# Routed experts in blocks of 512 rows and then of 128 rows, in place of blocks of 256 rows

## The diff under test

The rows of an expert are now padded to a multiple of 128. The dispatch makes two tables, each with the expert and the first column of every block: one of blocks of 512 rows (four tiles of 128), one of blocks of 128 rows for the up to three tiles that an expert has left. Stage e walks all long blocks and then all short blocks through the same buffers. Every block splits its weights as before. The column of a block is no longer worked out from its number: POOL and ACT read it from the table. PSUM's banks are used by half of a block in the long run and by block in the short run, and in a long block the third and fourth add go into the same two copies as the first and second.

```diff
-RB = 256
-RT = RB // P
+LONG = 4
+TILES = TOK * TOPK // P + EXPERTS - 1
+NCOL = TILES + 2 * LONG + 1
...
+            do(dve.tensor_scalar(parts_i[:, 0, :], cnti[:, :], LONG.bit_length() - 1, None, ALU.logical_shift_right))
+            do(dve.tensor_scalar(parts_i[:, 1, :], cnti[:, :], LONG - 1, None, ALU.bitwise_and))
...
+class Run:
+    def __init__(self, sem, tag, tiles, table, used_at, least, most, prev=None):
+        self.tiles, self.rows = tiles, tiles * P
+        self.fills = max(1, tiles * DC // 4)
+        self.halves = HID // P * self.rows // 512 or 1
...
+        long = Run(sem, "long", LONG, 0, 0, MIN_LONG, MAX_LONG)
+        short = Run(sem, "short", 1, 4 * P, 2, MIN_SHORT, MAX_SHORT, long)
...
+        def column(eng, run, b):
+            return eng.value_load(blk[0:1, bass.ds(b + (run.table + 2 * P), 1)], min_val=0, max_val=NCOL - run.tiles)
...
+            def gather(run, b, s):
+                free(pool, held, run, lambda r: r.t_filled, lambda r: r.fills, b, lasts)
+                col = column(pool, run, b)
+                pool.tensor_copy(ix[s][:, 0:run.tiles], ids[:, bass.ds(col, run.tiles), 0]).then_inc(run.ix_ready, 1)
+                hold(pool, run.ix_ready, b + 1, passed)
+                for i in range(run.tiles):
                     pool.indirect_dma_start(xg[s][:, i, :], None, t["xn"],
                                             bass.IndirectOffsetOnAxis(ap=ix[s][:, i:i + 1], axis=0))\
-                        .then_inc(gathered[s], 16)
+                        .then_inc(run.gathered[s], 16)
+
+            def landed(run, b, s, i):
+                if run is short:
+                    if isinstance(b, int) and b < 2:
+                        hold(pool, long.added[s], over(long, lasts[long], 32, 0), passed)
+                    else:
+                        hold(pool, short.added[s], (b - s) * 8, passed)
+                elif not isinstance(b, int) or b or i > 1:
+                    hold(pool, long.added[i % 2], b * 32 + i // 2 * 16, passed)
+
+            def add_rows(run, b, s):
+                hold(pool, run.y_emptied, (b + 1) * run.tiles, passed)
...
+                col = column(pool, run, b)
+                pool.tensor_copy(ox[s][:, 0:run.tiles], ids[:, bass.ds(col, run.tiles), 0]).then_inc(run.ox_ready, 1)
+                hold(pool, run.ox_ready, b + 1, passed)
+                for i in range(run.tiles):
+                    if run is long:
+                        landed(run, b, s, i)
+                    a = i % 2 if run is long else s
+                    pool.indirect_dma_start(t[f"base{a}"], bass.IndirectOffsetOnAxis(ap=ox[s][:, i:i + 1], axis=0),
+                                            rows[s][:, i, :], None, compute_op=ALU.add).then_inc(run.added[a], 16)
...
+            def gate_up(run, b, s, kind, i):
...
+                for h in ((i,) if run is long else range(HC)):
+                    out = dst[bank(run, i, s)][:, 0:512] if run is long else dst[s][:, h * P:(h + 1) * P]
+                    for k in range(DC):
+                        w0, x0 = (kind * DC + k) * HID + h * P, k * run.rows
+                        for n, (w, x) in enumerate(((wgu_hi, xT_hi), (wgu_hi, xT_lo), (wgu_lo, xT_hi))):
+                            last = pe.matmul(out, w[s][:, w0:w0 + P], x[s][:, x0:x0 + run.rows],
+                                             start=k == 0 and n == 0, stop=k == DC - 1 and n == 2)
+                last.then_inc(filled, 1)
...
+            def one(run, now, following, earlier):
+                b, s, turn = now
+                for n in range(2 * run.halves):
+                    if following and n < following[0].fills:
+                        transposes(*following, n)
+                    gate_up(run, b, s, n // run.halves, n % run.halves)
+                if earlier:
+                    down(*earlier)
```

More of the change, by code:

```diff
@@ L666, in stage_b @@
         onesf = sb("onesf", [P, EXPERTS])
[L667 to L671, removed]
+        bidx = sb("bidx", [P, 2])
+        bcmp = tmp[0][:, 0:2, :]
+        bsum = sb("bsum", [P, 4, 2])
+        table = sb("table", [P, 4, 2], I32)
+        lastp = sb("lastp", [P, 4], I32)
+        parts_i = sb("parts_i", [P, 2, EXPERTS], I32)
+        n_long, n_short, to_long, to_short = (slot[:, i, :] for i in range(4))
         ps_s = [ps(f"ps_s{r}", [P, 512]) for r in range(2)]
@@ new lines, in _ @@
+            do(dve.tensor_reduce(bsum[:, 2, :], bcmp, AX, ALU.add))
+            do(dve.tensor_tensor(n_short, to_short, n_short, ALU.subtract))
+            do(dve.tensor_tensor(bcmp, spread(n_short), ahead, ALU.is_le))
+            do(dve.tensor_tensor(bcmp, bcmp, spread(n_long), ALU.mult))
+            do(dve.tensor_reduce(bsum[:, 3, :], bcmp, AX, ALU.add))
+            do(dve.scalar_tensor_tensor(bsum[:, 3, :], bsum[:, 3, :], float(LONG), bidx[:, :], ALU.mult, ALU.add))
+            for i in (0, 2):
+                do(dve.tensor_scalar(table[:, i, :], bsum[:, i, :], float(EXPERTS - 1), None, ALU.min))
@@ new lines, in _ @@
+            do(dve.tensor_scalar(table[:, 1, :], bsum[:, 1, :], float(NCOL - LONG), None, ALU.min))
+            do(dve.tensor_scalar(table[:, 3, :], bsum[:, 3, :], float(NCOL - 1), None, ALU.min))
+            do(dve.tensor_scalar(to_short[:, EXPERTS - 1:EXPERTS], to_short[:, EXPERTS - 1:EXPERTS], float(MIN_SHORT), None,
+                                 ALU.max))
+            do(dve.tensor_scalar(lastp[:, 0:1], to_long[:, EXPERTS - 1:EXPERTS], -1.0, None, ALU.add))
+            do(dve.tensor_scalar(lastp[:, 0:1], lastp[:, 0:1], 1, None, ALU.logical_shift_right))
@@ L1405, in _ @@
                         scores_null(u)
+class Run:
[3 more added lines that the diff above has]
+        self.halves = HID // P * self.rows // 512 or 1
+        self.table, self.used_at, self.least, self.most, self.prev = table, used_at, least, most, prev
+        self.gathered = [sem(f"{tag}_gathered{s}") for s in range(2)]
+        self.gu_in = [sem(f"{tag}_gu_in{s}") for s in range(2)]
+        self.d_in = [sem(f"{tag}_d_in{s}") for s in range(2)]
+        self.ix_ready = sem(f"{tag}_ix_ready")
+        self.t_filled = sem(f"{tag}_t_filled")
+        self.xT_hi_ready = sem(f"{tag}_xT_hi_ready")
+        self.xT_lo_ready = sem(f"{tag}_xT_lo_ready")
+        self.gu_hi_ready = sem(f"{tag}_gu_hi_ready")
+        self.gu_lo_ready = sem(f"{tag}_gu_lo_ready")
+        self.d_hi_ready = sem(f"{tag}_d_hi_ready")
+        self.d_lo_ready = sem(f"{tag}_d_lo_ready")
+        self.g_filled = sem(f"{tag}_g_filled")
+        self.u_filled = sem(f"{tag}_u_filled")
+        self.sig_ready = sem(f"{tag}_sig_ready")
+        self.g_emptied = sem(f"{tag}_g_emptied")
+        self.h_ready = sem(f"{tag}_h_ready")
+        self.h_hi_ready = sem(f"{tag}_h_hi_ready")
+        self.h_lo_ready = sem(f"{tag}_h_lo_ready")
+        self.y_filled = sem(f"{tag}_y_filled")
+        self.y_emptied = sem(f"{tag}_y_emptied")
+        self.ox_ready = sem(f"{tag}_ox_ready")
+        self.added = [sem(f"{tag}_added{i}") for i in range(2)]
 def stage_e(nc, t):
@@ L1440, in stage_e @@
+        rows = [sb(f"rows{s}", [P, LONG, DIM]) for s in range(2)]
+        ps_t = [ps(f"ps_t{i}", [P, 512]) for i in range(2)]
+        ps_g = [ps(f"ps_g{i}", [P, 512]) for i in range(2)]
+        ps_u = [ps(f"ps_u{i}", [P, 512]) for i in range(2)]
+        ps_y = [ps(f"ps_y{i}", [P, DIM]) for i in range(2)]
         passed = t["passed"]
         const_in = sem("const_in")
-        gathered = [sem(f"gathered{s}") for s in range(2)]
-        gu_in = [sem(f"gu_in{s}") for s in range(2)]
-        d_in = [sem(f"d_in{s}") for s in range(2)]
@@ new lines, in stage_e, with over, last_pair, pair_before @@
+        short = Run(sem, "short", 1, 4 * P, 2, MIN_SHORT, MAX_SHORT, long)
+        def over(run, last, count, back):
+            return last * (2 * count) + count * (2 - back)
+        def last_pair(eng, run):
+            return eng.value_load(used[0:1, run.used_at:run.used_at + 1], min_val=run.least // 2 - 1, max_val=run.most // 2 - 1)
+        def pair_before(eng, run):
+            return eng.value_load(used[0:1, run.used_at + 1:run.used_at + 2], min_val=run.least // 2 - 2,
+                                  max_val=run.most // 2 - 2)
@@ new lines, in all_steps, with free @@
+        def all_steps(eng, run, step):
+            last = last_pair(eng, run)
+            step(0, 0, 0)
+            step(1, 1, 0)
+            step(2, 0, 1)
+            with eng.Fori(1, run.most // 2 - 1) as i:
+                with eng.If(i < last):
+                    step(i * 2 + 1, 1, i)
+                    step(i * 2 + 2, 0, i + 1)
+            return last
+        def free(eng, wait, run, sem_of, count_of, b, lasts):
+            if not isinstance(b, int) or b >= 2:
+                wait(eng, sem_of(run), count_of(run) * (b - 1))
+            elif run.prev:
+                wait(eng, sem_of(run.prev), over(run.prev, lasts[run.prev], count_of(run.prev), 1 - b))
@@ L1479, in _ @@
```

(236 more changed lines are left out.)

313 lines of the change are left out of this document (96 added, 217 removed).

## What the kernel has to compute

```python
topk_idx, w = _route(xf, router_w, e_bias)
fe = topk_idx.reshape(-1)
order = jnp.argsort(fe, stable=True)
tok = order // K
sorted_x = xf[tok]
group_sizes = jnp.bincount(fe, length=E).astype(jnp.int32)
g = jax.lax.ragged_dot(sorted_x, gate_w, group_sizes)
u = jax.lax.ragged_dot(sorted_x, up_w, group_sizes)
h = jax.nn.silu(g) * u
o = jax.lax.ragged_dot(h, down_w, group_sizes)
o = o * w.reshape(-1)[order][:, None]
routed = jnp.zeros_like(xf).at[tok].add(o)
```

## Baseline

| what | value |
|---|---|
| median of 3 executions (lowest, highest) | 5727.66 us (5720.47, 5727.96) |
| the profiled execution: its own time, its span | 5729.73 us, 5728.0 us |
| busy over the span: PE, DVE, ACT, POOL | 96%, 63%, 45%, 51% |
| blocks of stage e (count of its weight splits) | 278 |
| loads of an expert's weights (each of gate, up, down) | 62 |
| 3600 to 4200 us, inside stage e: PE, DVE, ACT, POOL busy | 590.97, 410.95, 376.22, 433.04 us |
| granted TensorE clock there; over the span | 1.00; 0.986 |

### Its profile

The page is one execution under the profiler, slowest core; times in us unless marked ns, Lnnn a source line. Parts: engine busy times, 40 slices in busy tenths (PEclk is TensorE's granted clock), DMA queues, the critical chain, the costliest instruction groups (busy, mean ns, idle before and its releaser), DMA issues. The chain is left out here.

```text
span 5728.0 us, 104729 instructions
## 1 busy us (share of the span) xinstructions
PE 5507.6 (96%) x33840; PEld 4603.8 (80%) x33840; DVE 3626.7 (63%) x7040; ACT 2579.8 (45%) x3737; POOL 2908.7 (51%) x2620
## 2 busy tenths in 40 slices
PE   8999979999999999999899999999999999999799
PEld 7888856666666666666899999999999999999686
DVE  5444436666667666555566666666666666666556
ACT  2222223333333333333566666666666666666410
POOL 2111112454545445311577777777777777777414
PEclk9999989999999999999999999999999999999899
DMA  6555454344344443432567667677787666676548
GB/s 216 182 181 176 168 152 125 111 119 126 111 134 124 120 120 111 126 111 80 143 118 154 131 134 167 134 154 155 172 205 176 133 134 154 133 154 111 136 167 281
DMA packets 478110, 836.20 MB, mean 146 GB/s; under 512 B 54273, under 2 KB 159490, under 8 KB 475251
## 3 DMA queue, kind: packets, MB, share of 16 engines
q1 hardware_dynamic: 337011, 541.90, 29.5%
q0 software_dynamic: 140928, 292.13, 27.2%
HBM read 501.55 MB, written 332.30 MB: 146 GB/s over the span
## 5 line engine op out<-in xcount | busy, mean ns | idle before, releaser
L1544 POOL DMA_INDIRECT mid_base<-e_rows,e_ox x556 | 1186.4, 2134 | 362.5 <-POOL e_ox L1539 267.2
L1652 DVE TENSOR_TENSOR e_wgu_lo<-e_wgu,e_wgu_hi 128x2048 fp32r<-128x2048 f32 x278 | 637.4, 2293 | 813.2 <-ACT e_wgu_hi L1576 813.2
L1532 POOL DMA_INDIRECT e_xg<-mid_xn,e_ix x556 | 619.7, 1115 | 340.3 <-POOL e_ix L1529 230.2
L1589 ACT CAST e_xT_hi<-e_ps_t 128x512 fp32r<-128x512 f32 x556 | 298.9, 590 | 967.1 <-PE e_ps_t L1717 967.1
L1730 PE MATMUL e_ps_g<-e_xT_hi,e_wgu_hi 128*128 128x256 f32 x2224 | 653.4, 294 | 12.5 <-issue 12.5
L1730 PE MATMUL e_ps_g<-e_xT_lo,e_wgu_hi 128*128 128x256 f32 x2224 | 630.5, 283 | 0.0
L1730 PE MATMUL e_ps_g<-e_xT_hi,e_wgu_lo 128*128 128x256 f32 x2224 | 630.2, 283 | 0.0
L1730 PE MATMUL e_ps_u<-e_xT_hi,e_wgu_lo 128*128 128x256 f32 x2224 | 629.4, 283 | 0.0
L1730 PE MATMUL e_ps_u<-e_xT_hi,e_wgu_hi 128*128 128x256 f32 x2224 | 629.4, 283 | 0.0
L1730 PE MATMUL e_ps_u<-e_xT_lo,e_wgu_hi 128*128 128x256 f32 x2224 | 629.4, 283 | 0.0
L933 POOL DMA_INDIRECT mid_ids<-b_pairs,b_cell x512 | 515.4, 1007 | 148.9 <-issue 147.9
(11 more groups left out here) (241 smaller groups left out, 13525.5 us busy)
## 6 DMA issues: line engine op xcount, KB each, us to landing
b_q<-mid_q_hi SPq DMA_DIRECT2D x128, 256.0 KB, 3.9
b_xT_hi<-mid_xT_hi SPq DMA_DIRECT2D x32, 1024.0 KB
b_xT_lo<-mid_xT_lo SPq DMA_DIRECT2D x32, 1024.0 KB
mid_base<-b_x SPq DMA_DIRECT2D x32, 1024.0 KB, 6.5
c_cell<-mid_base SPq DMA_DIRECT2D x128, 256.0 KB, 5.2
e_wgu<-in_gate_w SPq DMA_DIRECT2D x62, 512.0 KB, 5.4
e_wgu<-in_up_w SPq DMA_DIRECT2D x62, 512.0 KB, 6.8
e_wd<-in_down_w SPq DMA_DIRECT2D x62, 512.0 KB, 5.1
```

The lines of the kernel that those rows point to most:

```text
L1532: pool.indirect_dma_start(xg[s][:, i, :], None, t["xn"], bass.IndirectOffsetOnAxis(ap=ix[s][:, i:i + 1], axis=0))\
L1544: pool.indirect_dma_start(t[f"base{i}"], bass.IndirectOffsetOnAxis(ap=ox[s][:, i:i + 1], axis=0), rows[s][:, i, :], None, compute_op=ALU.a ...
L1589: act.copy(xT_hi[s][:, i * DC // 2 * RB:(i + 1) * DC // 2 * RB], ps_t[i][:, :]).then_inc(xT_hi_ready, 1)
L1652: dve.tensor_tensor(wgu_lo[s][:, :], wgu[s][:, :], wgu_hi[s][:, :].bitcast(F32), ALU.subtract)\
```

## Measured

Run time went up by 1.5%.

The kernel after the change takes 5809.47 us (median of 6 executions, 5807.46 to 5812.18) against 5725.22 us before (median of 6). The ratio is 1.0149, 95% interval 1.0136 to 1.0162: 1.5% slower. The profiled execution took 5799.45 us, its span is 5797.8 us, 70 us more than the span before.

A forecast was written before the change was run, and what follows sets the result against it. The prediction took TensorE to bound stage e, with GpSimd close behind. Stage e was summed as 2195 + 470 + 47 = 2712 us against 2647, a loss of 65 shaded to 40, giving 5768 us, between 5650 and 5890.

The forecast's parts named there:

- the 47 us set aside for it: Stage e, long blocks: GpSimd could pass TensorE, so 0.4 us was added per block, 47 us.
- 2195 + 470 + 47: Stage e after, in us: long run on TensorE, short blocks at 7.8 each, GpSimd's addition in long blocks; 2712 in all.
- The sum's loss of 65 us: Stage e: 2712 us forecast after the change against 278 x 9.52 = 2647 before, so 65 us lost.

## Review

### Why the prediction was right, and where its sum was not

The main cause of the measured outcome is this: the blocks themselves nearly cancel (120 blocks of 512 rows save 87 us, 52 blocks of 128 rows give 84 us of it back), and what remains is the price of two loops in place of one. The loops run over generous fixed counts, and a condition skips the rounds that have no block. With loop counts that fit this input, and nothing else changed, the kernel took 5747.24 us in place of 5809.47, so 62 of the 84 us lost go with rounds in which no block is done. The kernel before has 21 such rounds too, which it keeps in this comparison. Most of the rest lies at the change of run, where the long loop hands over to the short one: fitted counts leave 29 us of it.

- **The direction and the range** (5768 us, between 5650 and 5890, slower with a chance of 0.58) held: 5809 us, a loss of 84 us where 40 were forecast. The balance within the blocks was right in kind: the saving on the long blocks and the price of the short ones nearly cancel.
- **The counts** were estimated from the weight loads and the padding: about 532 tiles in 118 long and 60 short blocks. They were 532, 120 and 52. The estimate rested on a guess of 40 experts with half a tile of padding each, so that the tiles came out exactly is luck.
- **A long block** was put at 18.6 us on TensorE and 0.4 us more for GpSimd. It took 18.27 us: TensorE waited for gathers only 2.2 us in 600 of the long run, although adds now wait for earlier adds to land (84.4 us in the same 600). GpSimd did not pass TensorE, and the 47 us set aside for it were not needed.
- **A short block** was put at 7.8 us, by transfers and GpSimd, with TensorE at 5 us. It took 8.535 us, and the mechanism was another. VectorE and ScalarE, each in program order, wait for each other around a loop: the splits of the weights, the hidden values, the scaling of the results by ScalarE, the next weight split. Leaving the weight loads of short blocks out changed nothing (5808.96 us, period 8.4 to 8.5 us). Moving the scaling out of the loop changed nothing in sum either (5807.52 us), because late weights and gathers then took over at 8.6 us. With both, and the fitted loops, the period fell to 7.15 to 7.36 us and the kernel to 5682.22 us, 0.76% faster than before the change; it lacks weights that it needs, so this is a measure of the bounds only. Two bounds of nearly one height hid each other.
- **The order of work in a step** changed too, which the description of the change does not say. In the code of the kernel before, ScalarE and VectorE handle in step b the hidden values of block b-1, and ScalarE scales the results of block b-2; in the new kernel these are the hidden values of block b and the results of block b-1, at the end of the step. No run takes the new order apart from the smaller blocks, so how much of the loop each of them made is not shown.
- **TensorE's share of a short block** is about 7.25 us (7.15 and 7.36 by turns) and not 5: a matmul of 128 columns starts 0.112 us after the last, one of 256 columns took 0.119, so half the columns cost 94% of the time in gate and up. The Trainium skill, "TensorE: Matmul & The Clock Gate", section "Back-to-back issue gap", gives about 81 ns for a stream of weight load and matmul at 128 columns and about 131 ns at 512. This kernel's streams show 112 and 229 ns at a granted clock of 1.00, and the measurement decides. What agrees is that the spacing at 128 columns lies well above a quarter of that at 512.
- **The step that failed** is the sum's last line, "2195 + 470 + 47": it prices blocks and nothing between or behind them. It has no term for the rounds that are skipped (82 in place of 21) nor for starting the pipeline anew at the change of run. In the profiled executions these are 37 us at the end and 35 us at the change. The sum's loss of 65 us, which the prediction then shaded to 40, came near the 70 us between the two profiled executions only through an opposite error: the blocks together were priced 76 us too dear (2712 us forecast, 120 x 18.27 + 52 x 8.535 = 2636 measured), and at the measured prices they alone would have lost nothing against 278 x 9.498 = 2640. That the time came out on the side that was forecast is therefore partly luck.
- **What an empty round costs** was shown in both directions: 60 of them added to the kernel before made it 46 us slower (5769.59 against 5723.24 us), 0.75 us each on TensorE. The Trainium skill, "Advanced Engine Details and Errata", section "Control Flow Timing", gives about 108 ns for a compare-and-branch. A whole round cost 0.72 to 0.75 us here, and no run takes a round apart. The Trainium skill, "Runtime: NRT & Kernel Launch", section "Instruction fetch mechanics", says that a taken branch out of the fetched window costs a fetch by DMA. From 5410 to 5450 us, where TensorE ran through empty rounds, the queues show no instruction packet, so no run here shows that as the reason.

Left open: what holds the change of run. With fitted loops it still took 90.0 us for six intervals that would take 60.9 at their usual length. The two longest short intervals there, 17.8 and 16.2 us, lie where TensorE ran slowly: from 4985 to 5005 us of that run its granted clock was 0.50, the lower level of 1.2 GHz, and shortly before, it had waited 3.9 us for a gather to land. How much of the 29 us each of these makes was not taken apart. What a round does in its 0.72 us on TensorE, and 0.4 to 0.5 us on the other engines, is not shown either. And how much of the long periods with the scaling moved is late data and how much the granted clock of 0.93 that went with it was not taken apart.

### What to carry to other kernels

A loop with a fixed count and a condition inside costs for every round that does nothing, on every engine, and a design that splits one loop into two pays it twice, and a new start of the pipeline besides: put both into the sum, beside the price of the blocks. When blocks shrink or the order of work changes, work out again every per-block chain (splits in program order on two engines, weights, waits), since a chain that was hidden before can become the bound. When taking one suspected bound away changes nothing, take the two nearest away together before calling either innocent.

### What the runs showed of the hardware

- At 128 columns a float32r matmul with a new stationary operand is hardly cheaper than at 256: starts 0.112 us apart at 128 columns, 0.119 at 256, 0.229 at 512, at a granted clock of 1.00.
- An empty loop round costs TensorE 0.72 to 0.75 us in this kernel, VectorE 37.0 / 70 = 0.53 us and ScalarE 30.7 / 70 = 0.44 us. With 60 rounds added to the kernel before, VectorE's idle time at the same place rose from 7.99 to 40.25 us, 0.54 us a round.
- After its 50 us without work TensorE came back at a granted clock of 0.52, the lower level of 1.2 GHz (5455 to 5470 us): matmuls of 128 columns started 0.213 us apart in place of 0.112, so the last short block paid for the empty rounds a second time.
